# The float tiles ahead of the local products in a fused eight-core layer

## What was changed

The weights' order of arrival becomes: gate of tile 0 in two halves, up of tile 0, gate and up of tiles 1 and 2, and then the local weights. TensorE does the gate and up products of tiles 0, 1 and 2, then the local products, then `bounds`. GpSimd rounds the gate weights of tile 0 and makes both parts of both local weights, which ScalarE and VectorE shared with it before. The down weights of tiles 0, 1, 2 and 4 are split in other turns, and the float16 copies of x as well: the low one moves from turn 0 to turn 1. On VectorE `spread_bounds`, with the scaling of the scales now inside it, and `local_out` stand in turn 2, behind the low parts of the gate and up weights of tile 4. The parts of the diff that carry this:

```diff
+DOWN_PARTS_AFTER = {1: (0,), 2: (1,), 3: (2, 4)}
+assert ORDER[:5] == "BBBAB"
+
 TERM_AFTER = {u: n // 2 for n, u in enumerate(UNIT_A) if n % 2 == 0}
 FUSE_AFTER = {u: n // 2 for n, u in enumerate(UNIT_A) if n % 2 == 1}
 
 PROJECTION, DISTANCE = slice(0, CW), slice(CW, 2 * CW)
-PROJECTION_HALVES = (slice(0, CW // 2), slice(CW // 2, CW))
-DISTANCE_HALVES = (slice(CW, CW + CW // 2), slice(CW + CW // 2, 2 * CW))
-LOCAL_PARTS = DISTANCE_HALVES + (PROJECTION,)
+GATE_HALVES = (slice(0, CW // 2), slice(CW // 2, CW))
+LOCAL_PARTS = (DISTANCE, PROJECTION)
...
-            return pair[(u + 1) % 2]
+            return pair[u % 2 if u < SPLIT else (u + 1) % 2]
+
+        local_banks = pair[SPLIT % 2]
+
+        def turn(u):
+
+            return u + 1 if u < SPLIT else u + 2
...
-            for n, part in enumerate(LOCAL_PARTS):
-                sp.dma_start(lraw[:, part], wlocal[:, part]).then_inc(s_local[n], 16)
+            for n, half in enumerate(GATE_HALVES):
+                sp.dma_start(target(0)[:, half], source(0)[:, half]).then_inc(s_gate_half[n], 16)
+
             def third(u, p):
                 sp.dma_start(target(u)[:, PARTS[p]], source(u)[:, PARTS[p]]).then_inc(s_part[u][p], 16)
 
-            third(0, 0)
             third(0, 1)
-            sp.dma_start(vecs[:, :], vec).then_inc(s_vec, 16)
             for u in (1, 2):
                 third(u, 0)
                 third(u, 1)
+            for n, part in enumerate(LOCAL_PARTS):
+                sp.dma_start(lraw[:, part], wlocal[:, part]).then_inc(s_local[n], 16)
+            sp.dma_start(vecs[:, :], vec).then_inc(s_vec, 16)
             third(0, 2)
...
-            for n, part in enumerate(DISTANCE_HALVES):
+            for n, (half, rounded) in enumerate(zip(GATE_HALVES, (s_first_half, s_whi[0]))):
+                pool.wait_ge(s_gate_half[n], 16)
+                pool.tensor_scalar(whi[:, 0, half], raw[:, 0, half], 1.0, 1.0, ALU.mult, ALU.mult).then_inc(rounded, 1)
+            pool.wait_ge(s_id, 1)
+            pool.tensor_scalar(ones[:, :], ident[:, :], 0.0, 1.0, ALU.mult, ALU.add).then_inc(s_ones, 1)
+            for n, part in enumerate(LOCAL_PARTS):
                 pool.wait_ge(s_local[n], 16)
-                pool.tensor_scalar(lhi[:, part], lraw[:, part], 1.0, 1.0, ALU.mult, ALU.mult).then_inc(s_dhi, 1)
-                pool.wait_ge(s_dhi, n + 1)
-                pool.tensor_tensor(llo[:, part], lraw[:, part], lhi[:, part].bitcast(F32), ALU.subtract).then_inc(s_dlo, 1)
-
-            pool.tensor_scalar(ones[:, :], ident[:, :], 0.0, 1.0, ALU.mult, ALU.add).then_inc(s_ones, 1)
+                pool.tensor_scalar(lhi[:, part], lraw[:, part], 1.0, 1.0, ALU.mult, ALU.mult).then_inc(s_lhi, 1)
+                pool.wait_ge(s_lhi, n + 1)
+                pool.tensor_tensor(llo[:, part], lraw[:, part], lhi[:, part].bitcast(F32), ALU.subtract).then_inc(s_llo, 1)
...
-            act.wait_ge(s_local[2], 16)
-            for part in PROJECTION_HALVES:
-                act.activation(lhi[:, part], lraw[:, part], ACT.Copy).then_inc(s_phi, 1)
-            weights_high(0, 0)
             weights_high(0, 1)
-            for n in range(2):
-                act.wait_ge(s_xlo, n + 1)
-                act.activation(xhi16[:, both(n), :], turned[:, both(n), 0:ROWS], ACT.Copy, scale=XS).then_inc(s_xhi16, 1)
+            act.wait_ge(s_whi[0], 1)
             weights_high(1, 0)
             weights_high(1, 1)
             for u in range(UNITS):
                 coming = ORDER[u + 2] if u + 2 < UNITS else None
                 if u == UNIT_A[0]:
                     act.wait_ge(s_scales, 2)
-                act.wait_ge(s_gate, u + 2)
+                act.wait_ge(s_gate, turn(u))
                 act.activation(sg[:, u % 2, :], banks(u)[0][:, 0:ROWS], ACT.Silu,
                                scale=vecs[:, GSC + NTH[u]:GSC + NTH[u] + 1] if ORDER[u] == "A" else 1.0).then_inc(s_silu, 1)
                 if coming == "B":
                     weights_high(u + 2, 0)
-                act.wait_ge(s_free, u + 2)
+                act.wait_ge(s_free, turn(u))
                 if u >= HB:
                     act.wait_ge(s_down, u - HB + 1)
                 act.activation(parts_of_h(u)[0][:, u % HB, :], h32[:, u % 2, :], ACT.Copy).then_inc(s_hhi, 1)
...
                     integers_down(u + 2)
                 if coming == "B":
                     weights_high(u + 2, 1)
-                if u < SPLIT:
-                    weights_high(u, 2)
-                if coming == "B" and u + 2 >= SPLIT:
+                for late in DOWN_PARTS_AFTER.get(u, ()):
+                    weights_high(late, 2)
+                if coming == "B" and u + 2 > 4:
                     weights_high(u + 2, 2)
+                if u == 0:
+                    for n in range(2):
+                        act.wait_ge(s_xlo, n + 1)
+                        act.activation(xhi16[:, both(n), :], turned[:, both(n), 0:ROWS], ACT.Copy, scale=XS)\
+                            .then_inc(s_xhi16, 1)
                 if u in FUSE_AFTER:
...
             def local_out():
-                distance, projection = banks(-1)
-                dve.wait_ge(s_vec, 16)
-                dve.wait_ge(s_gate, 1)
+                distance, projection = local_banks
+                dve.wait_ge(s_gate, SPLIT + 1)
                 dve.tensor_scalar(delta[:, :], distance[:, 0:ROWS], vecs[:, LP:LP + 1], None, ALU.subtract).then_inc(s_dve, 1)
-                dve.wait_ge(s_up, 1)
+                dve.wait_ge(s_up, SPLIT + 1)
                 dve.tensor_scalar(up[:, 0, :], projection[:, 0:ROWS], 1.0, None, ALU.mult).then_inc(s_free, 1)
                 steps[0] += 1
                 dve.wait_ge(s_dve, steps[0])
-                dve.wait_ge(s_free, 1)
+                dve.wait_ge(s_free, SPLIT + 1)
...
             def spread_bounds():
-
+                dve.wait_ge(s_vec, 16)
+                for scales in (slice(GSC, GSC + JA), slice(USC, USC + JA)):
+                    dve.tensor_scalar(vecs[:, scales], vecs[:, scales], 1.0 / XS, None, ALU.mult).then_inc(s_scales, 1)
+                dve.wait_ge(s_scales, 2)
...
-            projection_low()
             weights_low(0, 0)
             weights_low(0, 1)
-            local_out()
             weights_low(1, 0)
             weights_low(1, 1)
-            dve.wait_ge(s_vec, 16)
-            for scales in (slice(GSC, GSC + JA), slice(USC, USC + JA)):
-                dve.tensor_scalar(vecs[:, scales], vecs[:, scales], 1.0 / XS, None, ALU.mult).then_inc(s_scales, 1)
-            dve.wait_ge(s_scales, 2)
 
             for u in range(UNITS):
                 coming = ORDER[u + 2] if u + 2 < UNITS else None
-                dve.wait_ge(s_up, u + 2)
+                dve.wait_ge(s_up, turn(u))
                 dve.wait_ge(s_silu, u + 1)
                 dve.scalar_tensor_tensor(out=h32[:, u % 2, :], in0=banks(u)[1][:, 0:ROWS],
                                          scalar=vecs[:, USC + NTH[u]:USC + NTH[u] + 1] if ORDER[u] == "A" else 1.0,
                                          in1=sg[:, u % 2, :], op0=ALU.mult, op1=ALU.mult).then_inc(s_free, 1)
-                if u == 0:
-                    for n in range(2):
-                        dve.wait_ge(s_xhi16, n + 1)
-                        dve.scalar_tensor_tensor(out=xlo16[:, both(n), :], in0=turned[:, both(n), 0:ROWS], scalar=XS,
-                                                 in1=xhi16[:, both(n), :], op0=ALU.mult, op1=ALU.subtract).then_inc(s_xlo16, 1)
                 if coming == "A":
                     integers(u + 2)
                 if coming == "B":
...
                     .then_inc(s_hlo, 1)
                 if coming == "B":
                     weights_low(u + 2, 1)
-                if u < SPLIT:
-                    weights_low(u, 2)
-                if coming == "B" and u + 2 >= SPLIT:
+                if u == 1:
+                    for n in range(2):
+                        dve.wait_ge(s_xhi16, n + 1)
+                        dve.scalar_tensor_tensor(out=xlo16[:, both(n), :], in0=turned[:, both(n), 0:ROWS], scalar=XS,
+                                                 in1=xhi16[:, both(n), :], op0=ALU.mult, op1=ALU.subtract).then_inc(s_xlo16, 1)
+                if u == 2:
+                    spread_bounds()
+                    local_out()
+                for late in DOWN_PARTS_AFTER.get(u, ()):
+                    weights_low(late, 2)
+                if coming == "B" and u + 2 > 4:
                     weights_low(u + 2, 2)
-                if u == 0:
-                    spread_bounds()
                 if u == 2:
...
-            def local_and_first():
-
-                distance, projection = banks(-1)
+            def first_tile():
                 gate, up_bank = banks(0)
-                for n in range(2):
-                    pe.wait_ge(s_dhi, n + 1)
-                    for k in (2 * n, 2 * n + 1):
-                        pe.wait_ge(s_xhi_act if k % 2 else s_xhi_dve, k // 2 + 1)
...
+            def first_tile():
```

(71 more changed lines are left out.)

## The computation

```python
xn = layernorm(x)                                  # 2048 rows of 512
delta = xn @ gate_w.T - local_point                # the "distance", 128 wide
up    = xn @ up_w.T                                # the "projection", 128 wide
s = up @ local_approx_output.T
for m in 1..6:                                     # Taylor terms; m > 4 only where |delta| <= 2.5
    s += (exp(m * log|delta| - discount[m-1]) * sign(delta)**m * up) @ fuse_weight[:, :, m-1].T
s += (silu(xn @ ffn_gate_w.T) * (xn @ ffn_up_w.T)) @ ffn_down_w.T        # B: float32, 1248 wide
g = silu((silu(xn @ (gate_t*gate_s).T) * (xn @ (up_t*up_s).T)) @ (down_t*down_s).T)   # A: ternary, 1792 wide
out = x + s * g
```

## Baseline

| | before |
|---|---|
| device time, median of 3 runs | 106.06 us (105.56 to 106.3) |
| device time of the profiled execution | 105.33 us |
| its span, slowest core | 103.6 us (cores 102.1 to 103.6) |
| TensorE matmul busy | 98.3 us, 95% of the span |
| VectorE, ScalarE, GpSimd busy | 73.6, 52.9, 6.2 us |
| waits of TensorE's matmuls from 6 to 60 us | one, 0.9 us, ahead of the first transposes |
| chain that ended last | TensorE 90%, DMA 4%, VectorE 2% |

### Profiler output for the unedited kernel

How to read it: one execution, slowest core, us unless ns; L and a number is a source line. 1 busy time by engine, 2 the same in 40 slices (tenths; PEclk the granted TensorE clock), 3 DMA queues, 4 the chain that set the end, 5 groups by cost and what they waited for, 6 DMA issues and landing times.

```text
span 103.6 us, 1898 instructions; the slowest of 8 cores (102.1 to 103.6 us)
## 1 busy us (share of the span) xinstructions
PE 98.3 (95%) x690; PEld 81.9 (79%) x690; DVE 73.6 (71%) x160; ACT 52.9 (51%) x114; POOL 6.2 (6%) x16
## 2 busy tenths in 40 slices
PE   5969999999999999999999999999999999999970
PEld 4737999978977877897788798789777788688870
DVE  0389789949897995985696975497677796603571
ACT  5156876259239657754864773646556734330000
POOL 2047530000000000000000000000000000000000
PEclk9999999999999999999999999999999999999999
DMA  2999999999999999999999999997000000000202
GB/s 40 242 201 253 272 336 318 335 331 328 355 349 295 325 278 340 372 344 309 317 328 338 335 325 342 305 332 282 18 0 0 6 3 0 0 0 0 101 12 89
DMA packets 6344, 22.67 MB, mean 219 GB/s; under 512 B 832, under 2 KB 1344, under 8 KB 6336
## 3 DMA queue, kind: packets, MB, share of 16 engines
q1 hardware_dynamic: 6336, 22.57, 67.1%
HBM read 22.04 MB, written 0.52 MB: 218 GB/s over the span
## 4 chain that ended last, share of the span: by engine, by line
PE 90%; DMA 4%; DVE 2%; issue 0%; SPq 0%
PE up L555 26%; PE gate L555 26%; PE turned L647 24%; PE turned L655 7%; DMA xrow<-in_x 4%; PE gate L655 2%; PE gate L560 2%; PE turned L674 1%; PE gate L663 1%; DVE bn L374 1%; PE turned L663 1%; PE turned L677 1%; PE up L560 0%; DVE h L530 0%; DVE xn L545 0%
## 5 line engine op out<-in xcount | busy, mean ns | idle before, releaser
L348 ACT ACTIVATE hhi<-h 128x256 f16<-128x256 f32 (+1 forms) x24 | 10.0, 417 | 26.0 <-DVE h L491 25.9
L398 DVE TENSOR_TENSOR wlo<-raw,whi 128x512 fp32r<-128x512 f32 x30 | 19.8, 687 | 3.1 <-ACT whi L309 2.8
L309 ACT ACTIVATE whi<-raw 128x512 fp32r<-128x512 f32 x30 | 17.7, 619 | 2.5 <-DMA raw<-in_wB 2.3
L491 DVE SCALAR_TENSOR_TENSOR h<-up,vecs,sg 128x256 f32<-128x256 f32 x14 | 6.7, 482 | 6.7 <-PE up L555 5.9
L505 DVE TENSOR_TENSOR hlo<-h,hhi 128x256 f16<-128x256 f32 (+1 forms) x24 | 10.1, 419 | 1.0 <-ACT hhi L348 1.0
L647 PE MATMUL turned<-wdown,hhi 128*128 128x512 f16 x28 | 10.7, 381 | 0.0
L647 PE MATMUL turned<-wdown,hlo 128*128 128x512 f16 x28 | 10.6, 379 | 0.0
L406 DVE TENSOR_SCALAR wint<-raw 128x1024 f16<-128x1024 int32 x14 | 9.6, 684 | 0.0
L302 ACT ACTIVATE wdown<-raw 128x512 f16<-128x512 int32 x14 | 8.6, 615 | 0.0
L555 PE MATMUL gate<-xhi,wint 128*128 128x256 f16 x56 | 8.4, 273 | 0.0
L555 PE MATMUL gate<-xlo,wint 128*128 128x256 f16 x56 | 8.4, 273 | 0.0
(11 more groups left out here) (119 smaller groups left out, 186.9 us busy)
## 6 DMA issues: line engine op xcount, KB each, us to landing
raw<-in_wA SPq DMA_DIRECT2D x14, 768.0 KB, 10.8
raw<-in_wB SPq DMA_DIRECT2D x7, 768.0 KB, 12.3
raw<-in_wB SPq DMA_DIRECT2D x9, 256.0 KB, 8.9
fraw<-in_wfuse SPq DMA_DIRECT2D x3, 512.0 KB, 13.6
xrow<-in_x SPq DMA_DIRECT2D x2, 256.0 KB, 3.6
lraw<-in_wlocal SPq DMA_DIRECT2D x2, 128.0 KB, 4.3
lraw<-in_wlocal SPq DMA_DIRECT2D x1, 256.0 KB, 5.9
fraw<-in_wfuse SPq DMA_DIRECT2D x1, 256.0 KB, 10.0
```

The costliest lines, as they stand in the source:

```text
L309: act.activation(whi[:, b % WB, PARTS[p]], raw[:, u % RAW, PARTS[p]], ACT.Copy).then_inc(s_whi[p], 1)
L348: act.activation(parts_of_h(u)[0][:, u % HB, :], h32[:, u % 2, :], ACT.Copy).then_inc(s_hhi, 1)
L398: dve.tensor_tensor(wlo[:, b % WB, part], raw[:, u % RAW, part], whi[:, b % WB, part].bitcast(F32), ALU.subtract).then_inc(s_wlo[p], 1)
L491: dve.scalar_tensor_tensor(out=h32[:, u % 2, :], in0=banks(u)[1][:, 0:ROWS], scalar=vecs[:, USC + NTH[u]:USC + NTH[u] + 1] if ORDER[u] == ...
```

## On the chip

The kernel now needs 8.6% more time.

| | before | after |
|---|---|---|
| device time, median | 106.06 us (105.56 to 106.3) | 114.6 us (114.45 to 115.25) |
| ratio, 95% interval | | 1.086 (1.0816 to 1.0903) |
| profiled execution, device time and span | 105.33 and 103.6 us | 114.56 and 112.8 us |
| TensorE matmul busy | 98.3 us | 101.2 us |
| VectorE, ScalarE, GpSimd busy | 73.6, 52.9, 6.2 us | 73.1, 52.2, 9.2 us |

A forecast was written before the change was run, and what follows sets the result against it. The prediction took TensorE to bound the kernel. It added the 5.7 us wait for spread to 106.06 us, giving 111.8, and 0.8 for the clock: 112.6 us, range 110.4 to 114.6.

The forecast's parts named there:

- TensorE has no idle time in which a delay could be made good: TensorE's matmuls were taken as busy through all of 9.0 to 11.6 us and all of 30 to 95 us.
- The start can return only tenths: At the kernel's start: local products already ran without idle time and the first gate tile waits for the same x.
- Spread is ready near 26.0 us and the wait costs 5.7 us: Ahead of bounds: spread, behind tile 4's low parts, lets TensorE go on near 26.1 us instead of 20.4, 5.7 us more.
- The way to the other side: Tile 4's weights land some 6 us sooner, spread comes at about 20.4 us, the start returns 0.4: 105.7 us.
- the term for the clock: After TensorE's wait, the clock may be low: 2 us of work at 1.2 GHz costs 2 us more; even odds, 0.8 added.

## Looking back

### Why the prediction was right in direction and place, and too low in size

The main cause of the 8.5 us (106.06 to 114.6 us) is one wait of TensorE and the low clock behind it. The small matmul on the scales' bound needs a 128 x 128 operand (spread) from VectorE, which VectorE now makes in its turn 2, behind the split of weights that come in one late transfer. On the slowest core TensorE stood 6.8 us, and that matmul began 6.16 us later than before. Work that took 3.16 us before then ran at half the clock and took 6.2 us. Together 9.17 us, and the spans of the two profiled executions differ by 9.2 (103.6 and 112.8); the medians differ by 8.5, as the profiled execution of the kernel before was 0.7 us below its median.

- **"TensorE has no idle time in which a delay could be made good": right.** From the second down product to the end it needed 80.04 us before and 80.10 after.
- **"The start can return only tenths": right, and it bought nothing.** TensorE began the last group of matmuls ahead of the small one at 19.18 us, and at 19.94 before; it only waited longer for the same operand. The prediction let it arrive near 20.4 us in both kernels, which does no harm to the sum, as the end is set by when the operand comes.
- **"Spread is ready near 26.0 us and the wait costs 5.7 us": right in mechanism, 0.5 us short.** It was ready at 26.42 us, mostly because ScalarE began on the late weights at 23.23 us and not at 22.80. The way to the other side, that these weights would land some 6 us sooner, did not come.
- **The step that failed is the term for the clock: even odds of 2 us more, entered as 0.8 us.** Even odds of 2 us would be 1.0, so the entry was low by its own words. It cost 3.0 us on the slowest core (1.7 to 3.0 on the eight): PEclk was 0.50 over the 6.2 us of work behind the idle stretch, and the kernel before with only this operand made late showed 0.50 over 6.2 us too. Filling the wait with matmuls on zeros kept the clock where it was and took 1.5 us off the total, 126.48 to 125.02 us, on a chip that granted 0.81 from 17 us on. With 3.0 in place of 0.8 the same sum gives 106.06 + 5.7 + 3.0 = 114.8 us, and the measured median is 114.6; that it comes so near is in part luck, as the wait was 6.2 us and not 5.7. The Trainium skill, in "TensorE: Matmul & The Clock Gate", section "HAM oscillation — how this bites in real kernels", tells of the same shape: a wait for DMA lets the clock fall and the next burst of matmuls starts cold. By that rule this term was to be entered whole, and the trace after agrees: 0.50 over the next 6.2 us on the slowest core.
- **What the prediction didn't see** is that this operand is not the only thing the new order of VectorE puts behind a transfer. With it alone made early again, the kernel took 1.023 (1.0163 to 1.0298) of the time of before, with a wait of 1.2 us early on and one of 0.8 us for the low part of a down weight that VectorE makes behind the same late weights. The second stayed hidden in the long wait.

The changed order of TensorE, the later loading of the local weights and GpSimd's larger share make at most a small part of the loss: with all three kept, and only VectorE's and ScalarE's order in the first three turns mended, the kernel took 1.0092 (1.0059 to 1.0126) of the time of before, 1.07 us more, about the size of the one wait of 1.1 us that its trace shows. GpSimd's larger share has a part in that wait: it is for a result of VectorE that stood behind an instruction of 0.29 us, which took 1.18 us beside GpSimd's. The opposite test agrees: the kernel before with nothing changed but the place of that operand took 114.15 us in place of 107.52, 1.0618 (1.0576 to 1.066). What the late local products would bring or cost with no wait left was not tried.

### What to carry to other kernels

In an engine that works in a fixed order, a result belongs behind nothing that arrives later than its user needs it: for each instruction that a change moves, look up when the transfers ahead of it in its new place land, and compare that with when its consumer asks. Where TensorE would stand still for as long as here (5 to 7 us), price the work behind the wait at half the clock as well; on the slowest core that was a third of the loss, and the matmuls that ran slowly were neither changed nor moved. A price for the clock that was read on one core is not that of another: in one execution the eight cores lost 1.7 to 3.0 us, and on a chip that granted 0.81 from 17 us on the slowest core lost 1.7.

### What the runs showed of the hardware

- VectorE and GpSimd were held up beside each other. Beside a GpSimd subtraction of two SBUF operands, the 128 x 128 tensor_scalar that takes 0.29 us alone took 1.17 and 1.18 us and ended within 0.1 us of GpSimd's instruction. In the changed kernel it is GpSimd that looks held up: its rounding of 128 x 512 took 1.11 us beside a subtraction by VectorE, and 0.62 us alone (the rows below). The Trainium skill, "SBUF — State Buffer", section "SBUF: two separate sides", says that the two engines share one pair of ports, which one instruction of either, on VectorE's side only in some forms, holds as an exclusive lock until it ends; these pairs agree with that. Not every overlap cost time: beside a GpSimd instruction on six columns that is recorded as 1.69 us long, a subtraction by VectorE took its usual 0.41 us. It matters for a change that gives GpSimd more to do: 6.2 us busy before, 9.2 after.

```profile
13.72 0.69 DVE L406 TENSOR_TENSOR wlo<-raw,whi 128x512 fp32r<-128x512 f32 x1
13.79 1.11 POOL L298 TENSOR_SCALAR lhi<-lraw 128x512 fp32r<-128x512 f32 x1 [5.02 <-DMA lraw<-in_wlocal]
...
16.24 0.62 POOL L298 TENSOR_SCALAR lhi<-lraw 128x512 fp32r<-128x512 f32 x1
```

- The granted clock differed between chips, and between the cores of one chip. The kernel before took 106.06, 107.52 and 119.14 us on three chips; on the third, both traced forms of the changed kernel ran at a PEclk of 0.81 to their ends. Yet in two of the seven executions of the kernel before there, cores 6 and 7 ran at a mean clock of 0.98 to 1.00 and spanned 103.2 to 104.4 us, as on the first chip. And on the second chip one execution of the changed kernel with the operand made early again took 121.3 us, not 109.55 to 110.95, with cores 4 to 7 at a mean clock near 0.83. So a time is of its chip and of its execution, and these runs do not show that the chip alone decides. The Trainium skill, "TensorE: Matmul & The Clock Gate", section "Seeing it yourself", describes a limiter that takes a whole die to 13/16 of the clock under dense matmuls of several cores; 13/16 is 0.8125, and the rows of 0.81 agree with that level. They do not agree with the whole die: while cores 6 and 7 kept nearly the full clock, cores 4 and 5 of the same die were at 0.83 to 0.84. Why the first chip kept 1.00 under the same load no run here shows.
- The relative loss was smaller at the lower clock: 8.6% on the chip at 1.00 and 6.0% on the one at 0.81. The time at which the operand is ready is set by a transfer and hardly moved (26.4 and 25.7 us), while TensorE began to wait for it later (19.8 and 20.9 us).
